# Where ScalarE copies the last layer's transposed probabilities in its step order

## The chip, the cores and the metric

The kernel runs on one core of one Trainium2 chip. The metric is the device time of the program in microseconds; a few executions are timed, and one further execution is profiled. Engines carry the names of the profile: PE is TensorE (PEld its weight loads), ACT is ScalarE, DVE is VectorE, POOL is GpSimd, SP is SyncE.

## The reference, cut to what matters

The input x has 64 graphs of 128 nodes with 256 features; adj is one 128 x 128 adjacency matrix. Four layers follow each other, each as "normalise, clip at zero, run a graph layer, add to x":

```python
h = jnp.maximum(_layernorm(x, axis=-1), 0.0)
x = x + _L0_gnn_ref(h, adj, ...)   # attention with 8 heads
h = jnp.maximum(_layernorm(x, axis=-1), 0.0)
x = x + _L1_gnn_ref(h, adj, ...)   # sum over neighbours
h = jnp.maximum(_layernorm(x, axis=-1), 0.0)
x = x + _L2_gnn_ref(h, adj, ...)   # graph attention: 4 heads, an output head, an FFN
h = jnp.maximum(_layernorm(x, axis=-1), 0.0)
x = x + _L3_gnn_ref(h, adj, ...)   # graph attention, one head: the last layer
```

The last layer is the one whose copy is moved:

```python
h = jnp.einsum('bnf,fo->bno', X, W)
e = jax.nn.leaky_relu(att_self + jnp.swapaxes(att_neigh, 1, 2), ALPHA)
e = e + NEG * (1.0 - adj)[None, :, :]
alpha = jax.nn.softmax(e, axis=-1)
out = jnp.einsum('bij,bjo->bio', alpha, h)
return jnp.concatenate([out, h], axis=-1)
```

## The kernel before, in words

The whole x lies in on-chip memory. Graphs are taken two at a time, which gives 32 groups. The work has three stages, one after the other: layer 0, layer 1, and a last stage in which layers 2 and 3 run together. Each engine runs its own `step2` function in the last stage, for t = 0 to 36 (`run_steps`, L52), and the order of the calls in it, written out by hand, is the order in which that engine executes. Engines meet only by semaphores (`wait_ge`, `then_inc`).

A step is a software pipeline over six groups at once. In step t, flag `f` stands for group t (projections and scores of layer 2), `m` for group t-1 (its four heads), `o2` for t-2 (the output head's product), `l` for t-3 (the output head's attention), `e` for t-4 (the FFN's end and the last normalisation) and `s` for t-5 (the last layer). In steps 5 to 31 all six are there; from step 32 on `f` is missing, from step 33 on `m` as well. The next group's normalisation for layer 2 (`pre_act`, L318, its activations on L325) is there up to step 30.

The last layer's part of a step, in the order of its data: TensorE transposes the normalised input (`last_hT`), multiplies it by the weights (`last_features`, L1654), builds the scores; ScalarE applies the leaky clip (`last_scores`) and, after VectorE has found the row maxima, the exponential (`last_exp`, L1140, writes t4). TensorE transposes t4 for the two graphs into PSUM bank 0 (`last_probs_T`, L1665, after the semaphore exp4). ScalarE copies the two transposes into the tile p4T (`last_probs_T` of ScalarE, L1148, which waits for pT4_full and raises pT4_ready). TensorE multiplies p4T by the features (`last_attend`, L1671), and VectorE adds the result to x (`last_sum`, L850 and L854).

What stands around the copy on ScalarE: the first two projection results are copied (`project_out(0)` and `(1)`, L1161), then comes `exp_head(2)` (L1168, the exponential of the third head), `pre_act` (two activations), `exp_head(3)` (L1168), `high_head(2)` (L1175, the high part of the third head's result), the copy, then the FFN's ReLU (L1282, which waits for u_full, raised by L1637), the other two projection copies and `last_pre` (L1155).

What stands around it on TensorE: `head(2)` and `head(3)` (L1551) with an output product (`out_product`, L1566) between them, the two transposes (L1665), the projection of the second graph (`project(1)`, L1538, twelve matmuls; its halves wait for the copies L1161), `last_attend` (four matmuls, L1671), `first_ffn` (twelve, L1637), `out_product(3)`. In step 32 the projection is missing and nine filler matmuls (`idle_work`, L1515) stand in its place. Matmuls of the next step begin with transposes of the normalised input (L1322). L1598 is the FFN's second product, L1608 the scores, L1628 the product of the output head's attention.

VectorE takes `exp_head`'s result in `elu_head` (L794), the high part in `low_head` (L799), and the ReLU's result in the rounding copy L978 and the subtraction L980.

Of the kernel before, what the change touches and what calls it, by code (L numbers as in the profile page):

```python
# [58 lines left out]
def positive(n):  # L59

    return not isinstance(n, int) or n > 0


def build_program(nc, x, adj, L0_gnn_Wq, L0_gnn_bq, L0_gnn_Wk, L0_gnn_bk, L0_gnn_Wv, L0_gnn_bv, L0_gnn_Wo,
# [10 lines left out]
    with ctx:  # L75
# [919 lines left out]
        def _(act):  # L995
# [112 lines left out]
            def step2(at):  # L1108
# [5 lines left out]
                s, gs, _ = at.group(5)  # L1114
# [29 lines left out]
                def last_probs_T():  # L1144
                    act.wait_ge(pT4_full, gs + 1)
                    if positive(gs):
                        act.wait_ge(at4_full, gs)
                    nc.scalar.copy(p4T[:, :, :], bank[0][:, 0:G * N].rearrange("p (c n) -> p c n", c=G)).then_inc(pT4_ready, 1)  # L1148
# [15 lines left out]
                def exp_head(i):  # L1164
                    act.wait_ge(hd2_full, gm * 4 + i + 1)
                    if i >= 2 or positive(gm):
                        act.wait_ge(hd2_lo, gm * 4 + i - 1)
                    nc.scalar.activation(em[:, i % 2], bank[3 + i % 2][:, :].rearrange("p (k n) -> p k n", k=KC),  # L1168
                                         ACT.Exp, bias=-1.0).then_inc(hd2_exp, 1)

                def high_head(i, gm):
                    act.wait_ge(hd2_elu, gm * 4 + i + 1)
                    if positive(gm):
                        act.wait_ge(wo2_full, gm * 4 - 3 + i)
                    nc.scalar.copy(headsT_hi[:, i].rearrange("p k c n -> p k (c n)"), em[:, i % 2]).then_inc(hd2_hi, 1)  # L1175
# [87 lines left out]
                    project_out(1)  # L1263
                if m:
                    exp_head(2)
                n, gn, _ = at.group(-1)
                if n and positive(gn - 1):
                    act.wait_ge(hT2_full, gn - 1)
                pre_act(act, 2, at)
                if m:  # L1270
                    exp_head(3)
                    high_head(2, gm)
                if s:
                    last_probs_T()
                if l:
                    act.wait_ge(u_full, gl + 1)
                    if positive(gl):
# [15 lines left out]


            run_steps(act, NG, step2, deepest=5, begun=0)


# [498 lines left out]
```

## Time and profile before

| | |
|---|---|
| time, median of 3 runs | 1408.12 us (1407.8 to 1409.06) |
| the profiled execution's own time | 1410.8 us |
| span of the profiled execution | 1409.0 us |
| busy share of the span: PE, PEld | 97%, 87% |
| busy share of the span: DVE, ACT, POOL | 80%, 72%, 31% |
| mean granted TensorE clock | 0.994 of full speed |

The span runs from the first to the last instruction; the profiled execution's own time has 1.8 us around it. Busy shares are means over three stages with different limits; the change lies in the last stage, which is read by itself below. A line number like L1148 is that line of the kernel. The end of a matmul is modelled in the profile, and matmuls overlap, so that handovers are better read from starts.

### The profile page before, as it was taken

Reading aid. Unit: us, or ns where it says so; the run is one execution under the profiler, and the core shown is the slowest. Engines: PE = TensorE matmul, PEld = TensorE weight load, DVE = VectorE, ACT = ScalarE, POOL = GpSimd, SP = SyncE. Lnnn points to the kernel's source line nnn. Section 1 sums busy time; section 2 is a strip of 40 time slices with the busy share of each in tenths; the row PEclk is TensorE's granted clock in tenths of the full one; section 3 lists DMA queues with packets and bytes.
Section 4 is the critical chain, followed back from the end, with each engine's and each line's share of the span. In section 5 each row is a group of like instructions: output and inputs, shape, how many; then the busy total and the mean of one; then the engine's idle time right before and its main releaser. Section 6 shows DMA issues by size and latency. Waiting matters only on the chain.

```text
span 1409.0 us, 32303 instructions
## 1 busy us (share of the span) xinstructions
PE 1364.2 (97%) x11589; PEld 1222.4 (87%) x11589; DVE 1125.2 (80%) x2732; ACT 1009.1 (72%) x3245; POOL 431.7 (31%) x748
## 2 busy tenths in 40 slices
PE   8999999999989998899999999999999999999996
PEld 7888888888878997789998999989989899899984
DVE  5788888777759887669888888898888888888775
ACT  4778888888875555677777777777777777777643
POOL 2122222122216664314233242332423324223211
PEclk9999999999999999999999999999999999999999
DMA  8500000000000000000000000000000000000000
GB/s 252 176 9 2 2 2 2 2 2 2 2 1 1 2 1 1 1 1 1 16 9 9 16 9 16 9 9 16 9 16 9 9 16 9 16 10 9 16 16 23
DMA packets 24000, 25.68 MB, mean 18 GB/s; under 512 B 1952, under 2 KB 23200, under 8 KB 23712
## 3 DMA queue, kind: packets, MB, share of 16 engines
q1 hardware_dynamic: 23120, 23.54, 5.3%
q8 instruction: 93, 1.52, 0.4%
q14 instruction: 67, 0.55, 0.1%
q10 hardware_dynamic: 720, 0.07, 0.0%
HBM read 15.21 MB, written 8.39 MB: 17 GB/s over the span
## 4 chain that ended last, share of the span: by engine, by line
PE 76%; ACT 15%; DVE 5%; issue 4%; POOL 1%; ACTq 0%; DVEq 0%; POOLq 0%
PE bank L1566 10%; PE bank L1538 7%; PE bank L1469 6%; PE bank L1352 6%; PE bank L1551 4%; PE bank L1375 4%; PE bank L1453 4%; PE bank L1322 4%; PE bank L1637 3%; PE bank L1598 3%; PE bank L1360 3%; ACT probs L1187 3%; PE bank L1440 2%; PE bank L1431 2%; ACT h L325 2%
## 5 line engine op out<-in xcount | busy, mean ns | idle before, releaser
L1019 ACT ACTIVATE probs<-bank,negtop 128x128 f32<-128x128 f32 x512 | 185.2, 413 | 48.6 <-DVE negtop L724 48.6
L538 POOL TENSOR_TENSOR probs<-probs,hide 128x512 f32<-128x512 f32 x64 | 88.4, 1402 | 401.1 <-ACT probs L1181 401.1
L1566 PE MATMUL bank<-wout_hi,headsT_hi 128*128 128x258 f32 x512 | 153.4, 300 | 0.0
L1566 PE MATMUL bank<-wout_lo,headsT_hi 128*128 128x258 f32 x512 | 144.7, 283 | 0.0
L1566 PE MATMUL bank<-wout_hi,headsT_lo 128*128 128x258 f32 x512 | 144.5, 282 | 0.0
L1551 PE MATMUL bank<-probsT,whs 128*128 128x128 f32 x1024 | 136.3, 276 | 0.2 <-ACT probsT L1195 0.2
L309 POOL TENSOR_TENSOR var_eps<-mv,eps_tile 128x2 f32<-128x2 f32 x96 | 30.6, 318 | 332.0 <-DVE mv L295 332.0
L1019 ACT ACTIVATION_READ_ACCUMULATOR probs<-bank,negtop 128x1 f32 x512 | 129.6, 253 | 0.0
L1551 PEld LDWEIGHTS bank<-probsT,whs 128*128 128x128 f32 x1024 | 124.4, 192 | 0.9 <-ACT probsT L1195 0.4
L1538 PE MATMUL bank<-wh_hi,hT_hi 128*128 128x512 f32 x256 | 107.2, 419 | 7.0 <-ACT whs L1161 4.8
L799 DVE TENSOR_TENSOR headsT_lo<-em,headsT_hi 128x512 fp32r<-128x512 f32 x128 | 90.8, 710 | 23.4 <-ACT headsT_hi L1175 22.0
L325 ACT ACTIVATE h<-x_all,shift,rstd 128x256 f32<-128x256 f32 x192 | 104.9, 597 | 4.3 <-POOL shift L315 4.3
L1566 PEld LDWEIGHTS bank<-wout_hi,headsT_hi 128*128 128x128 f32 x512 | 96.8, 189 | 7.4 <-issue 7.3
L1187 ACT ACTIVATE probs<-probs,negtop 128x128 f32<-128x128 f32 x256 | 99.4, 393 | 5.1 <-DVE negtop L804 5.0
L1538 PE MATMUL bank<-wh_hi,hT_lo 128*128 128x512 f32 x256 | 101.8, 398 | 0.0
L1538 PE MATMUL bank<-wh_lo,hT_hi 128*128 128x512 f32 x256 | 101.4, 396 | 0.0
L721 DVE TENSOR_REDUCE negtop<-bank 128x4 f32<-128x512 f32 x128 | 87.7, 685 | 13.0 <-PE bank L1440 13.0
L1566 PEld LDWEIGHTS bank<-wout_lo,headsT_hi 128*128 128x128 f32 x512 | 97.3, 190 | 0.0
L1566 PEld LDWEIGHTS bank<-wout_hi,headsT_lo 128*128 128x128 f32 x512 | 96.8, 189 | 0.0
L794 DVE SCALAR_TENSOR_TENSOR em<-em,bank 128x512 f32<-128x512 f32 x128 | 85.8, 672 | 4.8 <-ACT em L1168 4.6
L1175 ACT CAST headsT_hi<-em 128x512 fp32r<-128x512 f32 x128 | 80.9, 633 | 4.4 <-DVE em L794 2.9
L1375 PE MATMUL bank<-consts,probs 128*128 128x128 f32 x512 | 74.6, 278 | 6.0 <-ACT probs L1019 3.7
(246 smaller groups left out, 4563.6 us busy)
## 6 DMA issues: line engine op xcount, KB each, us to landing
x_all<-in_x SPq DMA_DIRECT2D x32, 256.0 KB, 2.8
out_x<-x_all SPq DMA_DIRECT2D x32, 256.0 KB, 2.1
wh<-in_L_gnn_W_heads SPq DMA_DIRECT2D x2, 512.0 KB, 9.7
a_heads<-in_L_gnn_a_heads SPq DMA_DIRECT2D x1, 1024.0 KB, 11.9
wout<-in_L_gnn_W_out SPq DMA_DIRECT2D x1, 1024.0 KB, 11.1
raw<-in_L_gnn_W SPq DMA_DIRECT2D x1, 512.0 KB, 4.6
ffn<-in_L_gnn_w SPq DMA_DIRECT2D x2, 256.0 KB, 7.1
probsT<-in_L_gnn_Wq SPq DMA_DIRECT2D x1, 256.0 KB, 3.7
```

Source lines behind the costliest of these rows:

```text
L325: last = nc.scalar.activation(h[:, p, c, :], x_all[:, bass.ds(g * G + c, 1), :].rearrange("p a d -> p (a d)"), ACT.Relu, bias=shift[:, p, ...
L538: nc.gpsimd.tensor_tensor(probs[:, c], probs[:, c], hide2[:, :, :], ALU.add).then_inc(masked2, 1)
L721: nc.vector.tensor_reduce(negtop0[:, r, :], bank[4 + r][:, :].rearrange("p (k n) -> p k n", k=4), AX.X, ALU.max, negate=True).then_inc(top ...
L794: nc.vector.scalar_tensor_tensor(em[:, i % 2], em[:, i % 2], 1.0, bank[3 + i % 2][:, :].rearrange("p (k n) -> p k n", k=KC), ALU.min, ALU. ...
L799: nc.vector.tensor_tensor(headsT_lo[:, i].rearrange("p k c n -> p k (c n)"), em[:, i % 2], headsT_hi[:, i].rearrange("p k c n -> p k (c n) ...
L1019: last = nc.scalar.activation(probs[:, r, i, :], bank[4 + r][:, i * N:(i + 1) * N], ACT.Exp, bias=negtop0[:, r, i:i + 1], scale=float(DH) ...
L1187: last = nc.scalar.activation(probs[:, c, hh, :], probs[:, c, hh, :], ACT.Exp, bias=negtop2[:, c, hh:hh + 1], accum_out=sum2[:, c, hh:hh + 1])
L1352: last = nc.tensor.matmul(dst[:, o * G * N:(o + 1) * G * N], w[:, k, o * N:(o + 1) * N], src[:, k].rearrange("p c n -> p (c n)"), start=(k ...
L1375: last = nc.tensor.transpose(bank[2 + r % 2][:, k * N:(k + 1) * N], probs[:, r, k, :], ident)
L1538: last = nc.tensor.matmul(bank[1 + half][:, :], src[:, k, c, :], w[:, k, 2 * half:2 * half + 2, :].rearrange("p h o -> p (h o)"), start=(k ...
L1551: last = nc.tensor.matmul(bank[3 + i % 2][:, (o * G + c) * N:(o * G + c + 1) * N], whs[:, pm, c, i * D + o * N:i * D + (o + 1) * N], probs ...
L1566: last = nc.tensor.matmul(bank[5 + c][:, 0:D + 2], src[:, i, o, c, :], w[:, k, :], start=(k == 0 and src is headsT_hi and w is wout_hi), s ...
```

## The change

In ScalarE's `step2` the call of `last_probs_T` is moved up: from behind `exp_head(3)` and `high_head(2)` to directly behind `exp_head(2)`, ahead of the wait for hT2_full and the next input's normalisation. Nothing else is touched; the copy keeps its two waits (pT4_full, and at4_full of the group before).

```diff
                 if m:
                     exp_head(2)
+                if s:
+                    last_probs_T()
                 n, gn, _ = at.group(-1)
                 if n and positive(gn - 1):
                     act.wait_ge(hT2_full, gn - 1)
                 pre_act(act, 2, at)
                 if m:
                     exp_head(3)
                     high_head(2, gm)
-                if s:
-                    last_probs_T()
                 if l:
                     act.wait_ge(u_full, gl + 1)
```

## Rows read from the trace of the kernel before

**Rows 1.** Windows view: stretch and length, busy us per engine, granted clock, DMA.

```profile
1025.91:1051.25 25.34, 25.16 (x191) 23.05 (x192) 21.68 (x55) 19.00 (x56) 8.17 (x14) 1.00 0.04 12
671.11:1329.78 658.67, 653.74 (x4966) 598.97 (x4966) 563.12 (x1397) 493.43 (x1454) 208.92 (x331) 1.00 0.04 12
```

**Rows 2.** Waits view, 671.5 to 1330: us in total, times, longest us.

```profile
PE bank L1671 <- ACT p4T L1148: 3.1, 18, 0.4
PEld bank L1671 <- ACT p4T L1148: 15.5, 26, 0.8
PEld bank L1538 <- ACT whs L1161: 6.9, 26, 0.3
...
PEld bank L1608 <- DVE right L890: 5.4, 26, 0.2
```

**Rows 3.** Chain of waits, step 20: start us, us, what.

```profile
1048.95 0.98 ACT h L325 x2
...
1050.81 0.39 ACT p4T L1148
```

**Rows 4.** Timeline of TensorE, step 20: start us, us, what, idle before.

```profile
1043.29 0.39 PE L1538 MATMUL bank<-wh_hi,hT_lo 128*128 128x512 f32 x1
1043.52 1.05 PE L1628 MATMUL bank<-p3T,wh 128*128 128x128 f32 x8
1044.41 1.06 PE L1551 MATMUL bank<-probsT,whs 128*128 128x128 f32 x8
1045.22 0.36 PE L1566 MATMUL bank<-wout_hi,headsT_hi 128*128 128x258 f32 x1
...
1047.64 0.38 PE L1665 MATMUL bank<-consts,t 128*128 128x128 f32 x2
...
1050.70 0.40 PE L1538 MATMUL bank<-wh_hi,hT_lo 128*128 128x512 f32 x1
1051.25 0.71 PE L1671 MATMUL bank<-h,p4T 128*128 128x128 f32 x4 [0.16 <-ACT p4T L1148]
1051.72 0.36 PE L1637 MATMUL bank<-outT_hi,ffn_hi 128*128 128x256 f32 x1
...
1054.67 0.60 PE L1322 MATMUL bank<-consts,h 128*128 128x128 f32 x4
```

**Rows 5.** Timeline of ScalarE, step 20.

```profile
1048.37 0.59 ACT L1168 ACTIVATE em<-bank 128x512 f32<-128x512 f32 x1
1048.84 1.09 ACT L325 ACTIVATE h<-x_all,shift,rstd 128x256 f32<-128x256 f32 x2
1049.83 0.59 ACT L1168 ACTIVATE em<-bank 128x512 f32<-128x512 f32 x1
1050.30 0.62 ACT L1175 CAST headsT_hi<-em 128x512 fp32r<-128x512 f32 x1
...
1053.43 0.84 ACT L1282 ACTIVATE probs<-bank,b_c 128x256 f32<-128x256 f32 x2 [2.23 <-PE bank L1637]
```

**Rows 6.** Timeline of VectorE, step 20.

```profile
1050.98 0.68 DVE L794 SCALAR_TENSOR_TENSOR em<-em,bank 128x512 f32<-128x512 f32 x1
1051.58 0.69 DVE L799 TENSOR_TENSOR headsT_lo<-em,headsT_hi 128x512 fp32r<-128x512 f32 x1
...
1054.30 0.43 DVE L978 CAST uT_hi<-probs 128x512 fp32r<-128x512 f32 x1 [1.31 <-ACT probs L1282]
```

**Rows 7.** Timeline of ScalarE, step 32.

```profile
1348.41 1.05 ACT L1168 ACTIVATE em<-bank 128x512 f32<-128x512 f32 x2
```

**Rows 8.** Timeline of TensorE, step 32.

```profile
1348.55 0.44 PE L1665 MATMUL bank<-consts,t 128*128 128x128 f32 x2 [0.59 <-ACT t L1140]
1348.83 2.11 PE L1515 MATMUL bank<-hide,ident_bf 128*128 128x512 bf16 x9
...
1351.86 0.71 PE L1671 MATMUL bank<-h,p4T 128*128 128x128 f32 x4 [0.93 <-ACT p4T L1148]
```

**Rows 9.** Chain of waits, a later piece that step 32 feeds.

```profile
1356.12 1.71 PE bank L1598 x12
```

## The prediction

> **What bounds the kernel now.** I read the trace by stage first, then asked who waits, then followed the chain, and only then went to single instructions. The reader is to see one small wait that comes back in every step.
>
> The windows view gives one steady step of the last stage (25.34 us, from one first value product of the last layer, L1671, to the next) and the 26 step lengths that start with step 5 [rows 1]. In the step TensorE's matmuls cover 25.16 us, VectorE 21.68, ScalarE 19.00 and GpSimd 8.17. The granted clock is 1.00, so TensorE runs at its upper level, 2.4 GHz. TensorE is the engine that never rests: what shortens a step is time in which its next matmul was late.
>
> The waits view over that stretch [rows 2] names what TensorE's matmuls waited for: only L1671, for ScalarE's copy of the last layer's transposed probabilities (tile p4T, L1148), 3.1 us in all, the longest 0.4. On the weight-load side the same pair has 15.5 us in 26 steps, the longest 0.8; next come ScalarE's copies for the projection (6.9) and VectorE's right-hand factors (5.4), which the change does not touch.
>
> The chain of waits [rows 3] shows why the copy is late. It runs through ScalarE's normalisation of the next input (L325, 0.98 us) and what stands behind it to the copy at 1050.81, then to L1671. The copy's own input was there long before: the two transposes start at 1047.64 and take 0.38 us, so they were done by about 1048.02 [rows 4]. The copy sits ready for 2.8 us behind other ScalarE work.
>
> **What the change removes.** In steps 5 to 31 TensorE has twelve projection matmuls (L1538) ahead of L1671. The last starts at 1050.70, and L1671 at 1051.25, 0.55 us later. Unstalled, the same form of projection hands over to another group of the same shape (L1628) in 0.23 us, 1043.29 to 1043.52 [rows 4]. That is 0.32 us a step. The group of four then takes 0.47 us to L1637's start; eight of L1628, unstalled, take 0.89 (1043.52 to 1044.41), so four take 0.445: 0.025 more. **I take 0.345 us a step.** The bounds: the recorded idle time alone, 0.16 us, from below, since the ends of matmuls are modelled; from above, eight of L1551 take 0.81 (1044.41 to 1045.22), so four 0.405, and the saving is 0.385. The middle value is the nearest, because it is the same pair of shapes. In one of the 27 steps the idle time was 0.4 instead of 0.16 [rows 2], another 0.24.
>
> Where the copy goes: the third head's exponential starts at 1048.37 and the normalisation now follows at 1048.84 [rows 5]. The copy takes that place and lasts 0.38 us (0.39 in [rows 3]), so it ends near 1049.22, 1.7 us ahead of the 1050.93 at which TensorE can use it. Its input is ready 0.82 us before 1048.84. So it waits for nothing.
>
> **What it moves.** One ScalarE instruction per step with its one semaphore increment; it issues no DMA, and SyncE's and GpSimd's queues are not passed. It passes two normalisation activations, the fourth head's exponential and the third head's rounding copy (L1175). Each comes later by at most the copy's 0.38 us, and I cost them at nothing for these reasons:
> - The normalised input is complete at 1049.93 [rows 5] and first read by the transposes at 1054.67 [rows 4]: 4.7 us of cover, 4.0 when both move.
> - The fourth head's exponential ends at 1050.42; VectorE takes it at 1050.98 [rows 6], behind its own list: 0.56 against 0.38.
> - The rounding copy ends at 1050.92 and VectorE reads it at 1051.58 [rows 6]: 0.66 against 0.38. If either cover were gone, 0.38 us would fall on VectorE, which has 1.31 us of rest before L978 [rows 6], 0.97 after the gain.
> - ScalarE itself waits 2.23 us for L1637 afterwards [rows 5]; it will wait about 1.9.
>
> First the row, for the one thing that speaks against the move: a copy whose transposes were late would hold all four of those instructions, and in the steady steps the row says they are 0.82 us early. The Trainium skill (TensorE: Matmul & The Clock Gate, section Architectural detail: the array is 16× 32×32, not 1× 128×128) says ScalarE's queue is strictly first in, first out, so that nothing behind a waiting copy can pass it. By the row the price is nothing; by that rule any lateness would be paid by everything behind; it is the slower rival below.
>
> **Where the stall goes.** Everything that TensorE needs next depends on its own earlier work or is early: VectorE has left its list at 1052.99 (1.31 us before 1054.30, [rows 6]) and the next step's transposes start at 1054.67 [rows 4], 1.7 us of room for a shift of 0.345. L1637 releases ScalarE's ReLU, which releases L978; that pair moves earlier with TensorE. So the steady step should fall from 25.34 to about 24.99 us, and what is late next is the copy for the first projection half (6.9 us in 26 steps, 0.27 each).
>
> **The end.** Step 32 is the last with heads; no next input is left. The copy stands behind a rounding copy that waits for VectorE, and TensorE sits idle 0.93 us ahead of L1671 [rows 8]. By the change the copy is due behind the first of the two exponentials that start at 1348.41 [rows 7], near 1348.88; the transposes (1348.55, 0.44 us) end at 1348.99, so it waits 0.1 us, and ends near 1349.4. TensorE is covered meanwhile by nine filler matmuls (1348.83, modelled end 1350.94) [rows 8]. With the same 0.16 us between a modelled end and the next start, L1671 can begin at 1350.78 instead of 1351.86: 1.08 us. The chain runs from there through L1637 and VectorE to L1598 at 1356.12 [rows 9], so I pass it whole: 1.1 with the group's 0.025. Steps 33 to 36 have no heads and no normalisation, so the copy stands where it stood.
>
> **Sum.** 27 × 0.345 = 9.3; plus 0.24; plus 1.1: **10.6 us**. The profiled execution took 1410.8 us with a span of 1409.0; it should become 1400.2 and 1398.4. The runs' median is 1408.12, 2.7 below the profiled execution; the same sum taken off gives **1397.5 us**.
>
> **Rivals.**
> (a) Only the recorded idle time is worth anything, because the handover was paid anyway or a following wait takes half: 27 × 0.16 + 0.24 + 0.93 = 5.5 us, **1402.6**. For it: matmul ends are modelled. Against it: starts are observed, and they give 0.32.
> (b) The copy was not what ended last, or TensorE, being 0.345 us early, meets another wait of that size: **1408.1**, no change. For it: the copies for the projection hold weight loads in the same steps [rows 2]. Against it: those stand ahead of the moved copy on ScalarE and are not touched, and no other engine has less than about 0.97 us to spare after the gain. That the change doesn't do what it says falls here.
> (c) Slower: the transposes come late and the copy, first in the queue, holds ScalarE for D us. Its place is behind the third head's exponential. The copy has 1.7 us to spare, today's stall of 0.32 is back at D = 2.0, and from there each 0.1 us costs 2.7 us over 27 steps: D = 2.2 gives about **1412**, if step 32 keeps its 1.1 us and its neighbours lose nothing. The transposes would have to end 3 us later than they do. Against it: the 0.82 us lead. For it: step 32, where they are 0.1 us late, with no work of value behind.
>
> **How the numbers follow.** Forecast 0.85, (a) 0.06, (b) 0.06, (c) 0.03. The predicted time is the forecast's, 1397.5. The range takes the upper bound of the saving, 27 × 0.385 + 0.24 + 1.14 = 11.8, and 0.3 us for the fastest run below the median: 1396.0. Above it reaches over (a) with the 0.9 us by which the slowest run lies over the median: 1403.5. That leaves (b) and (c) out, 0.09. A measurement can tell about 0.2% from no change, 2.8 us, so: faster 0.91 (forecast and (a)), within 0.2% 0.06, slower 0.03.
>
> **What would show it.** Right: the wait of L1671 for p4T gone from the steady steps, 0.23 us from the last L1538 to L1671, steps of 24.99 us, the copy directly behind the exponential with no wait, ScalarE's wait for L1637 near 1.9, VectorE's before L978 near 0.97, and the gain in step 32. Wrong: a wait of ScalarE ahead of the copy, a new wait of VectorE for the fourth head's exponential, a larger wait of the projection for its copies, or a step that stays at 25.3 us.

## The result, and the profile after

The changed kernel takes 1394.68 us (median of 4 runs, 1394.31 to 1395.02) against 1408.59 for the kernel before beside it: a ratio of 0.9899, 95% interval 0.9882 to 0.9917, or 11.7 to 16.6 us. The forecast was 1397.5 us, with a range that began at 1396.0: the direction is right, the gain was put too low, 10.6 us where 13.9 were measured, and the time lies 1.3 us below the range. The profiled execution took 1395.02 us, its span 1393.2.

The windows view, from L1671 of step 5 to L1671 of step 31, answers to the second row of [rows 1]. The columns are the stretch, its length, PE, PEld, DVE, ACT and POOL busy, the granted clock, DMA:

```profile
667.87:1315.27 647.40, 646.65 (x4967) 600.89 (x4966) 562.89 (x1397) 494.00 (x1455) 209.02 (x331) 1.00 0.04 12
```

26 steps take 647.40 us instead of 658.67: 24.90 a step, 0.43 less than before, and 0.09 less than the 24.99 of the prediction. TensorE's idle time in them falls from 4.9 us (658.67 less 653.74) to 0.75. The waits view of the same steps has no wait left on the matmul side; on the weight-load side these three stay, and they are the three of before, the projection's now the largest:

```profile
PEld bank L1538 <- ACT whs L1161: 7.0, 26, 0.3
PEld bank L1566 <- issue: 6.4, 26, 0.2
PEld bank L1608 <- DVE right L890: 5.3, 26, 0.2
```

Four views of step 20 now. First TensorE's matmuls, which answer to the last L1538, L1671 and L1637 of [rows 4]:

```profile
1041.14 0.39 PE L1538 MATMUL bank<-wh_hi,hT_lo 128*128 128x512 f32 x1
1041.36 0.61 PE L1671 MATMUL bank<-h,p4T 128*128 128x128 f32 x4
1041.72 0.36 PE L1637 MATMUL bank<-outT_hi,ffn_hi 128*128 128x256 f32 x1
```

From L1538's start to L1671's it is 0.22 us (0.55 before), and from there to L1637's 0.36 (0.47 before). The first is what was forecast; the second is not. It is no accident of step 20: in all 27 steps from 5 to 31 the second is 0.36 or 0.37 us after and 0.46 or 0.47 before. The weight loads say why. Before:

```profile
1051.25 0.52 PEld L1671 LDWEIGHTS bank<-h,p4T 128*128 128x128 f32 x4 [0.59 <-ACT p4T L1148]
1051.69 0.19 PEld L1637 LDWEIGHTS bank<-outT_hi,ffn_hi 128*128 128x128 f32 x1
```

After:

```profile
1041.14 0.64 PEld L1671 LDWEIGHTS bank<-h,p4T 128*128 128x128 f32 x4
1041.70 0.19 PEld L1637 LDWEIGHTS bank<-outT_hi,ffn_hi 128*128 128x128 f32 x1
```

p4T is the operand that is loaded as weights. Before, its first load and the first matmul start together at 1051.25, so the group takes its load on the way: its second matmul starts about 0.21 us behind the first, where it is about 0.11 after. After, the first load starts at 1041.14, 0.22 us ahead of the first matmul at 1041.36, while the last projection matmul runs. The Trainium skill (TensorE: Matmul & The Clock Gate, section Architectural detail: the array is 16× 32×32, not 1× 128×128) says that TensorE can draw a weight load ahead of matmuls in flight. This row agrees, with its 0.22 us, and the row of before shows the condition: the operand has to be there.

ScalarE, which answers to [rows 5]:

```profile
1038.81 0.59 ACT L1168 ACTIVATE em<-bank 128x512 f32<-128x512 f32 x1
1039.29 0.37 ACT L1148 COPY p4T<-bank 128x256 f32<-128x256 f32 x1
1039.54 1.11 ACT L325 ACTIVATE h<-x_all,shift,rstd 128x256 f32<-128x256 f32 x2
1040.54 0.60 ACT L1168 ACTIVATE em<-bank 128x512 f32<-128x512 f32 x1
1041.02 0.63 ACT L1175 CAST headsT_hi<-em 128x512 fp32r<-128x512 f32 x1
1043.43 0.84 ACT L1282 ACTIVATE probs<-bank,b_c 128x256 f32<-128x256 f32 x2 [1.79 <-PE bank L1637]
```

The copy stands directly behind the exponential, without a wait, and ends at 1039.66, 1.7 us early. It pushes what follows by 0.25 us (1039.29 to 1039.54), less than the 0.38 that was allowed for. VectorE, which answers to the last row of [rows 6], had 1.31 us of rest there and keeps 0.88:

```profile
1044.30 0.43 DVE L978 CAST uT_hi<-probs 128x512 fp32r<-128x512 f32 x1 [0.88 <-ACT probs L1282]
```

The chain of waits no longer leaves TensorE in this part of the step, where [rows 3] led through ScalarE:

```profile
1038.48 3.04 PE bank L1538 x12
1041.52 0.45 PE bank L1671 x4
1041.97 1.42 PE bank L1637 x12
```

Step 32, which answers to [rows 8]: the nine fillers start at 1334.22, the matmuls of L1671 follow with no idle time, 1.94 us later, where it was 3.03 before:

```profile
1334.22 2.11 PE L1515 MATMUL bank<-hide,ident_bf 128*128 128x512 bf16 x9
1336.16 0.61 PE L1671 MATMUL bank<-h,p4T 128*128 128x128 f32 x4
1336.52 0.36 PE L1637 MATMUL bank<-outT_hi,ffn_hi 128*128 128x256 f32 x1
```

### The profile page after: what moved, and what is told of

Same layout as the page of the kernel before. It is cut to its first block, busy times and chain, and to the rows that moved or that the text cites. A ratio compares the mean times of both kernels' runs of the same rounds, so it can differ in the third digit from the quotient of the medians.

```text
span 1393.2 us, 32303 instructions
## 1 busy us (share of the span) xinstructions
PE 1353.3 (97%) x11589; PEld 1222.0 (88%) x11589; DVE 1124.7 (81%) x2732; ACT 1010.1 (73%) x3245; POOL 432.1 (31%) x748
## 4 chain that ended last, share of the span: by engine, by line
PE 90%; ACT 4%; DVE 3%; issue 2%; POOL 1%; DVEq 0%; POOLq 0%; ACTq 0%
PE bank L1566 13%; PE bank L1538 13%; PE bank L1551 8%; PE bank L1469 6%; PE bank L1352 6%; PE bank L1375 4%; PE bank L1453 4%; PE bank L1322 4%; PE bank L1637 3%; PE bank L1598 3%; PE bank L1360 3%; PE bank L1440 2%; PE bank L1431 2%; PE bank L1654 2%; PE bank L1628 2%
## 5 line engine op out<-in xcount | busy, mean ns | idle before, releaser
L1566 PE MATMUL bank<-wout_hi,headsT_hi 128*128 128x258 f32 x512 | 153.5, 300 | 0.0
L1566 PE MATMUL bank<-wout_lo,headsT_hi 128*128 128x258 f32 x512 | 144.8, 283 | 0.0
L1566 PE MATMUL bank<-wout_hi,headsT_lo 128*128 128x258 f32 x512 | 144.3, 282 | 0.0
L1551 PE MATMUL bank<-probsT,whs 128*128 128x128 f32 x1024 | 136.3, 276 | 0.2 <-ACT probsT L1195 0.2
L1551 PEld LDWEIGHTS bank<-probsT,whs 128*128 128x128 f32 x1024 | 124.4, 192 | 0.9 <-ACT probsT L1195 0.4
L1538 PE MATMUL bank<-wh_hi,hT_hi 128*128 128x512 f32 x256 | 107.3, 419 | 7.1 <-ACT whs L1161 4.8
L1566 PEld LDWEIGHTS bank<-wout_hi,headsT_hi 128*128 128x128 f32 x512 | 96.7, 189 | 7.4 <-issue 7.3
L1538 PE MATMUL bank<-wh_hi,hT_lo 128*128 128x512 f32 x256 | 101.5, 397 | 0.0
L1538 PE MATMUL bank<-wh_lo,hT_hi 128*128 128x512 f32 x256 | 101.3, 396 | 0.0
L1566 PEld LDWEIGHTS bank<-wout_lo,headsT_hi 128*128 128x128 f32 x512 | 97.3, 190 | 0.0
L1566 PEld LDWEIGHTS bank<-wout_hi,headsT_lo 128*128 128x128 f32 x512 | 96.8, 189 | 0.0
```

What stands on the lines that cost most here:

```text
L1538: last = nc.tensor.matmul(bank[1 + half][:, :], src[:, k, c, :], w[:, k, 2 * half:2 * half + 2, :].rearrange("p h o -> p (h o)"), start=(k ...
L1551: last = nc.tensor.matmul(bank[3 + i % 2][:, (o * G + c) * N:(o * G + c + 1) * N], whs[:, pm, c, i * D + o * N:i * D + (o + 1) * N], probs ...
L1566: last = nc.tensor.matmul(bank[5 + c][:, 0:D + 2], src[:, i, o, c, :], w[:, k, :], start=(k == 0 and src is headsT_hi and w is wout_hi), s ...
```

## The experiments

Each kernel was timed against the kernel before in the same session; line numbers shift by a few where lines were added. The diffs are against the changed kernel where nothing else is said, and "..." marks lines left out.

**The changed kernel and the kernel before, once more.** No edit. For the changed kernel:

> The changed kernel once more, against the kernel before. Theory A: the change is worth what the trace shows from step 5 on, 26 steps of 0.42 us and one of 0.66, plus 1.2 us in step 32, together 12.8 to 13.0 us (ratio 0.9908), and the 2.9 us by which the first profile of the changed kernel was ahead before step 5, where the order of the work is the same, are scatter between executions. Theory B: these 2.9 us belong to the change as well; then 15 to 16 us (ratio 0.989).

Measured: 1394.40 against 1408.05 us, ratio 0.9901 (0.9888 to 0.9915). That is 13.7 us, and the interval holds both theories; the trace of the next run has to decide. For the kernel before:

> The kernel before itself, profiled again. Theory A: the first value product of the last layer (L1671) of step 5 starts anywhere from 667.5 to 671.5 us, so that the start of the last stage scatters by some us between executions, while the steps stay at 25.33 us; the ratio is 1.000 within 0.1%. Theory B: it starts at 671 again, within 0.5 us.

Measured: 1408.0 us, ratio 0.9999 (0.9990 to 1.0008). The windows view of its profile, same columns as above:

```profile
667.89:1326.56 658.67, 653.73 (x4966) 598.95 (x4966) 563.08 (x1397) 493.42 (x1454) 208.90 (x331) 1.00 0.04 12
```

The last stage's steps take 658.67 us again, to the hundredth, but L1671 of step 5 starts at 667.89, not at 671.11, and the span is 1405.8, not 1409.0. So the time up to step 5 scatters by 3.2 us between executions of the same kernel, and of the 15.8 us between the first two profiles' spans about 3 are not the change's. Theory A holds in both runs, with 0.8 us of the first that its 12.9 do not cover.

The two profiles also show where most of the 3.2 us arise: long before the last stage, where TensorE's granted clock differs. Eight matmuls there (L1453), in the first profile and then in this one:

```profile
62.87 3.68 PE L1453 MATMUL bank<-woT,att0T 128*128 128x256 f32 x8 [1.71 <-DVE att0T L716]
62.43 1.99 PE L1453 MATMUL bank<-woT,att0T 128*128 128x256 f32 x8 [1.71 <-DVE att0T L716]
```

Both come after the same 1.71 us without a matmul. In the first profile the granted clock then was 0.50 from 64 to 66 us (the lower level, 1.2 GHz), in the second 1.00, and the two are 0.45 us apart at 60 us and 2.1 us from 75 us on. Another 1.05 us come between 400 and 430 us, where the mean granted clock was 0.89 in the first and 0.94 in the second.

Counted by stretches the change is worth 11.3 us in these 26 steps, 0.32 (the late start) ahead of L1671 in step 5, 1.19 from step 31 to step 32 (22.08 to 20.89 us) and 0.12 in the next: 12.9 us.

**The move in step 32 alone.**

```diff
                 if m:
                     exp_head(2)
-                if s:
+                if s and at.t == NG:
                     last_probs_T()
...
                     high_head(2, gm)
+                if s and at.t != NG:
+                    last_probs_T()
```

> The copy is moved in step 32 alone; all other steps keep the order of before. If step 32's idle time passes to the end whole: 1.1 to 1.2 us faster than before (ratio 0.9992), steps of 25.33 us, L1671 of step 32 close behind the ninth filler matmul. If VectorE's list took it back: no change.

Measured: 1406.90 against 1408.05 us, ratio 0.9994 (0.9985 to 1.0003). The times alone can't tell 1.1 us from nothing. The trace can: the 26 steps take 658.66 us as before, the fillers start at 1345.74, and L1671 follows 1.94 us later as in the changed kernel. From L1671 of step 31 to that of step 33 it is 36.65 us, where both profiles of the kernel before have 37.84: 1.2 us, and from there to the end of the span nothing is lost again (41.4 us in this kernel and in the second profile of the kernel before).

```profile
1345.74 2.10 PE L1517 MATMUL bank<-hide,ident_bf 128*128 128x512 bf16 x9
1347.68 0.61 PE L1673 MATMUL bank<-h,p4T 128*128 128x128 f32 x4
```

**The copy behind the normalisation.**

```diff
                     exp_head(2)
-                if s:
-                    last_probs_T()
...
                 pre_act(act, 2, at)
+                if s:
+                    last_probs_T()
                 if m:
                     exp_head(3)
```

> The copy stands behind the next input's normalisation and ahead of the fourth head's exponential, one place later than in the changed kernel. Theory: all that counts is that the copy ends about 0.3 us ahead of the last projection matmul's successor; here it ends near 1050.2 in the time of the first trace, 0.7 ahead, so the gain is the same, 12.8 to 13.0 us. Rival: passing the normalisation is itself worth something (the earlier copy, or the later normalisation); then it is 1 us or more worse than the changed kernel.

Measured: 1395.07 us, ratio 0.9909 (0.9894 to 0.9923); 26 steps take 647.40 us, what the changed kernel takes. So passing the normalisation has no worth of its own.

**The copy behind the fourth head's exponential.**

```diff
                     exp_head(2)
-                if s:
-                    last_probs_T()
...
                 if m:
                     exp_head(3)
+                if s:
+                    last_probs_T()
+                if m:
                     high_head(2, gm)
```

> The copy stands behind the fourth head's exponential and ahead of the third head's rounding copy: by the first trace it ends at about 1050.7, when the last projection matmul starts and 0.2 us ahead of the moment at which L1671 can start. Theory (the saving is 0.32 us of late start plus 0.105 us of weight load that lies open): the start is on time and the load is at the edge, so 27 steps of 0.32 to 0.42 us and 1.2 us at most in step 32, 9 to 13 us in all; the second of the four matmuls follows the first by 0.11 us if the load was ahead, by 0.21 if not. Rival (the copy must pass the exponential as well): under 5 us.

Measured: 1394.94 us, ratio 0.9904 (0.9890 to 0.9917); 26 steps take 647.61 us, 0.2 us more than in the changed kernel. Nearly all of the gain is there when the copy passes a single instruction; the rival falls. Its first weight load,

```profile
1041.33 0.61 PEld L1672 LDWEIGHTS bank<-h,p4T 128*128 128x128 f32 x4
```

starts 0.04 us behind the start of the last projection matmul (1041.29), and the matmul at 1041.53 is on time. One place later in the list is that of the kernel before, which is too late.

**Pushing the copy past that edge.** From there (the diffs are against the kernel just described), one or two copies into idle tiles were put ahead of it in steps 5 to 31. They add work alone.

```diff
                         act.wait_ge(at4_full, gs)
+                    if f:
+                        nc.scalar.copy(bo_row[:, 0, 0:192], bank[0][:, 0:192])
                     nc.scalar.copy(p4T[:, :, :], ...)
```

```diff
                         act.wait_ge(at4_full, gs)
+                    if f:
+                        nc.scalar.copy(bo_row[:, 0, :], bank[0][:, 0:256])
+                        nc.scalar.copy(degb_row[:, 0, 0:128], bank[0][:, 0:128])
                     nc.scalar.copy(p4T[:, :, :], ...)
```

> As e5_behind_exp3, with one more copy (192 columns, into an idle tile) ahead of the copy in steps 5 to 31, so that p4T is ready some 0.2 us later: about when L1671 could start, which leaves no time for its weight load. Theory (two terms: the late start, and a weight load that lies open): L1671 starts within 0.05 us of its unstalled time, but the second of its four matmuls follows after up to 0.21 us instead of 0.11: steps up to 0.1 us longer than 24.90, up to 2.8 us in all. Rival (the start alone counts, and the rest of the 0.42 us lies elsewhere): steps of 24.90 us and the time of e5_behind_exp3.

> As e5_behind_exp3, with two more copies (256 and 128 columns, into idle tiles) ahead of the copy in steps 5 to 31, so that p4T is ready some 0.4 us later, about 0.2 us behind the moment at which L1671 could start. Theory: a late start of 0.2 us and the open weight load of 0.105 us: steps near 25.2 us, about 8 us slower than e5_behind_exp3. Rival (the start alone counts): steps of 25.1 us, 5.4 us slower.

Measured: 1397.97 us with one copy (ratio 0.9921, 0.9907 to 0.9934) and 1404.41 with two (0.9964, 0.9952 to 0.9977), against 1409.17 for the kernel before. 26 steps take 650.67 and 656.17 us, 25.03 and 25.24 each. TensorE's timeline with one copy:

```profile
1043.65 0.40 PE L1541 MATMUL bank<-wh_hi,hT_lo 128*128 128x512 f32 x1
1043.91 0.71 PE L1674 MATMUL bank<-h,p4T 128*128 128x128 f32 x4
1044.38 0.36 PE L1640 MATMUL bank<-outT_hi,ffn_hi 128*128 128x256 f32 x1
```

and its weight load:

```profile
1043.91 0.52 PEld L1674 LDWEIGHTS bank<-h,p4T 128*128 128x128 f32 x4 [0.29 <-ACT p4T L1150]
```

This is the case that takes the two terms apart. The matmuls start 0.26 us after the last projection matmul, 0.03 late and no more, and their side shows no idle time; still the group takes 0.47 us to the next instead of 0.36, because load and first matmul start together. In steps 5 to 30 the start is 0.23 to 0.26 us behind the last projection matmul's and the group takes 0.46 or 0.47 throughout. The step is 0.12 us longer than with the copy at the edge (650.67 less 647.61, over 26). With two copies the start is late too, 0.47 us, and the group again takes 0.47:

```profile
1022.35 0.39 PE L1542 MATMUL bank<-wh_hi,hT_lo 128*128 128x512 f32 x1
1022.82 0.71 PE L1675 MATMUL bank<-h,p4T 128*128 128x128 f32 x4
1023.29 0.36 PE L1641 MATMUL bank<-outT_hi,ffn_hi 128*128 128x256 f32 x1
```

So the late start is paid one for one, and 0.105 us come on top when the load starts together with its matmul instead of behind the last projection matmul. Leads between these 0 us and the 0.20 us of the kernel without the extra copies were not measured. The theory of two terms gave 25.2 us for the second kernel, and 25.24 was measured; the start alone gave 25.1. For the first it gave up to 0.1 us more than 24.90, and 0.13 was measured, 0.03 of it the start.

**The copy ahead of the projection copies, too early.**

```diff
                     last_exp()
+                if s:
+                    last_probs_T()
                 if f:
                     project_out(0)
...
                     exp_head(2)
-                if s:
-                    last_probs_T()
```

> The copy stands ahead of the first two projection copies, where its transposes are not done yet. Theory: ScalarE takes its list in order, so it waits about 0.65 us for the transposes, and the first projection copy comes 0.9 us later; TensorE's projection waits for it 0.9 us more in each of 27 steps, against 0.42 us gained at L1671: about 0.5 us a step, 13 us slower than before (1421 us). Rival: the projection has cover for it, and the time is that of the changed kernel.

Measured: 1420.79 us, ratio 1.0088 (1.0074 to 1.0101), 12.9 us slower; 26 steps take 671.67 us, 25.83 each. ScalarE, then TensorE, in one step:

```profile
1053.52 0.37 ACT L1148 COPY p4T<-bank 128x256 f32<-128x256 f32 x1 [0.55 <-PE bank L1665]
1053.79 1.09 ACT L1161 ACTIVATE whs<-bank 128x512 f32<-128x512 f32 x2
```

```profile
1053.10 0.38 PE L1665 MATMUL bank<-consts,t 128*128 128x128 f32 x2
1054.44 0.51 PE L1538 MATMUL bank<-wh_hi,hT_hi 128*128 128x512 f32 x1 [0.96 <-ACT whs L1161]
```

The copy waits 0.55 us for the transposes, the projection copy behind it waits with it, and TensorE idles 0.96 us ahead of the projection. This is the mechanism of the slower rival, three instructions further up. The Trainium skill (TensorE: Matmul & The Clock Gate, section Architectural detail: the array is 16× 32×32, not 1× 128×128) gives ScalarE's queue as strictly first in, first out. These rows agree: the projection copy starts only behind the copy that waited 0.55 us.

**Three more copies ahead of the moved one.** They go into idle tiles and add work alone.

```diff
+                    for spare in (edge[:, :].bitcast(BF16), bo_row[:, 0, :], degb_row[:, 0, :]):
+                        nc.scalar.copy(spare, bank[0][:, 0:G * N])
                     nc.scalar.copy(p4T[:, :, :], ...)
```

> In the changed kernel, three more copies of the same transposes into tiles that are idle by then, ahead of the copy: what follows on ScalarE comes some 0.8 us later still, 1.1 to 1.2 us later than in the kernel before, and the copy itself ends 0.8 us later. Theory: p4T is still 0.8 us ahead of L1671; the fourth head's exponential is late for VectorE by 0.3 to 0.6 us, which VectorE's rest before L978 (0.9 us) takes up: the time of the changed kernel within 0.1%. Rival (the move is at the edge of its cover): 0.3 us or more a step lost, 8 us slower than the changed kernel.

Measured: 1398.65 us, ratio 0.9932 (0.9919 to 0.9946). As a time that is neither: about 4 us slower than the changed kernel, half of what the rival gave. The trace parts it. The steady steps are free, 647.20 us for 26; VectorE now waits 0.47 us a step for the fourth head's exponential (12.3 us in 26 steps) and its rest before L978 has shrunk to 0.3 us, as the theory said. Waits of VectorE in these steps:

```profile
DVE em L794 <- ACT em L1170: 12.3, 26, 0.5
DVE uT_hi L978 <- ACT probs L1284: 8.2, 26, 0.3
```

The loss is in steps 33 to 36, where nothing hides the copy: ScalarE's timeline in step 33,

```profile
1350.62 0.37 ACT L1149 CAST edge<-bank 128x256 bf16<-128x256 f32 x1 [0.53 <-PE bank L1667]
1350.88 0.38 ACT L1149 COPY bo_row<-bank 128x256 f32<-128x256 f32 x1
1351.15 0.39 ACT L1149 COPY degb_row<-bank 128x256 f32<-128x256 f32 x1
1351.41 0.41 ACT L1150 COPY p4T<-bank 128x256 f32<-128x256 f32 x1
```

puts 0.79 us (1350.62 to 1351.41) between the transposes and p4T, and TensorE's waits for p4T from step 33 on sum to 5.2 us in 4 waits, against 1.8 in the changed kernel: 3.4 of the 4 us. The expectation missed this because it spoke of the steady steps only.

**A version that removes the next wait as well.** ScalarE makes the first projection copy ahead of the last layer's exponential; TensorE does half of the second graph's projection ahead of the transposes; the copy stands behind the normalisation.

```diff
+                if f:
+                    project_out(0)
                 if s:
                     last_exp()
                 if f:
-                    project_out(0)
                     project_out(1)
                 if m:
                     exp_head(2)
-                if s:
-                    last_probs_T()
...
                 pre_act(act, 2, at)
+                if s:
+                    last_probs_T()
...
-                def project(c):
-                    for half in range(2):
+                def project(c, halves=(0, 1)):
+                    for half in halves:
...
+                if f:
+                    project(1, (0,))
                 if s:
                     last_probs_T()
                 if f:
-                    project(1)
+                    project(1, (1,))
```

> Another order that also takes away the next wait: ScalarE makes the first projection copy ahead of the last layer's exponential, TensorE does the first half of the second graph's projection ahead of the two transposes, and the copy p4T stands behind the normalisation. Theory: besides the 12.9 us of the change, the projection's wait for its first copy (0.27 us of weight load in each step, about as much at the matmuls) goes: 5 to 7 us more, near 1389 us. Rival: the transposes now come late and the copy holds ScalarE, or VectorE's list becomes the bound: no better than the changed kernel.

Measured: 1387.64 us, ratio 0.9853 (0.9840 to 0.9867), 20.2 us faster than the kernel before and about 7 faster than the change. TensorE's matmuls cover the 26 steps without a gap that the profile shows, 24.62 us each:

```profile
668.04:1308.06 640.02, 640.02 (x4967) 599.15 (x4966) 562.82 (x1397) 493.66 (x1456) 208.87 (x331) 1.00 0.04 12
```

The weight-load wait of the projection (7.0 us in 26 steps, 0.27 each) is gone from the waits view. Three edits went together here, and which of them carries the 0.28 us a step was not tried.

## Why the prediction was right or wrong

**What was wrong: one term of the sum.** "The group of four then takes 0.47 us to L1637's start; eight of L1628, unstalled, take 0.89, so four take 0.445: 0.025 more." The group measures 0.36 unstalled, so the term is 0.105 us, four times as large. The averaging of L1628 was the fault: it counted a full 0.11 us after the fourth matmul, while L1637's first start follows L1671's last by only 0.03 us, in both kernels. The row for the right size was among those shown: eight of L1551 take 0.81 us to L1566, which is seven times 0.111 and 0.03. Four by the same rule take three times 0.111 and 0.03, which is 0.36; halving the 0.81 to 0.405 counted more than that. The same averaging made the upper bound of 0.385 a step, and with it the range's lower end, too tight. A step gives 0.32 + 0.105 = 0.425 us instead of 0.345, and 27 of them are 2.2 us more than forecast. What lay behind it was not read either: the weight-load row of the kernel before, where the first load of L1671 starts together with its first matmul at 1051.25. The experiment with the matmuls almost on time shows that term by itself.

**Smaller misses.** From step 31 on it is 1.19 and 0.12 us. The 1.19 are step 32's earlier start, 1.09 where 1.08 was forecast, and the term of step 31; the 0.12 are the term of step 32, which had been put at 0.025. VectorE's rest was to be 0.97 us and is 0.88, and the steps were to take 24.99 and take 24.90, by the same amount. With 12.9 us from the traces, 1408.12 would have become 1395.2, so that this term alone puts the time below the range. The medians give 13.9 and 13.7 us; the 0.8 to 1.0 us between stays open, and the time up to step 5 alone scatters by more. The copy moved what follows by 0.25 us and not by the 0.38 that was allowed for, which made the covers safer than they had been worked out.

**What held.** The wait of L1671 for p4T was what bounded the steady step, and no new wait took its place: the matmul side waits for nothing there, and the weight-load wait of the projection, which the prediction named as next, stayed at 7.0 us. The late start is 0.32 to 0.33 us, as read from starts; rival (a), the recorded idle time of 0.16, falls. The instructions that were passed cost nothing. The experiment with three more copies shows how much cover there is: VectorE did wait for the late exponential there, its rest ahead of L978 took that up with 0.3 us left, and the steady steps lost nothing. Rival (b) falls with the step of 24.90. Rival (c) did not come, since the copy does not wait, but its mechanism is real three instructions further up, where 13 us were expected and 12.9 measured.

## What to carry to other kernels

When a late operand of the engine that never rests is made early, count two things: the late start, read from starts, and the weight load that lay open because of it, read from the weight-load rows at the handover to the next group. The time of a short group is not a share of a longer one's: count its starts and the one handover at its end. A copy for that engine needs only to pass the instruction that makes it too late: passing one was worth nearly as much here as passing four, and going too far up, ahead of its own input, cost as much as the change gained. Compare stretches of two traces before their spans, since the parts that the change can't reach may scatter by more than the missing term.

## What the runs showed of the hardware that was not expected

A matmul group whose weights come late is slower inside as well: 0.47 us against 0.36 for the same four matmuls, at a granted clock of 1.00 in both. Up to step 5 the same kernel took 671.11 us in one execution and 667.89 in another, while the 26 steps behind agreed to 0.01 us; the same 1.71 us without a matmul was followed by a granted clock of 0.50 in one and 1.00 in the other. A ScalarE copy of 256 columns lasts 0.37 us but moves its successor by only 0.25.
